# Loads of the first expert weights tied to softmax steps, images ahead of later weights, and routing by sorted maximum and index search

**Profiler page.** The page is one execution under the profiler, slowest core; times in us unless marked ns, Lnnn a source line. Parts: engine busy times, 40 slices in busy tenths (PEclk is TensorE's granted clock), DMA queues, the critical chain, the costliest instruction groups (busy, mean ns, idle before and its releaser), DMA issues. The chain is left out here.

```text
span 365.3 us, 8684 instructions
## 1 busy us (share of the span) xinstructions
PE 338.1 (93%) x3672; PEld 242.6 (66%) x3672; DVE 206.5 (57%) x643; ACT 98.1 (27%) x188; POOL 40.9 (11%) x87
## 2 busy tenths in 40 slices
PE   3899749999899998999999999999999999899895
PEld 3676336688677543957769586685986766776665
DVE  2927355489999896323333432334253548869854
ACT  1232613557544242010101101011003113332250
POOL 8503220201101102000000000000020111011100
PEclk9999976999999999999999999999999999999999
DMA  7959950000000000999549612000000000000005
GB/s 264 343 131 277 264 126 2 2 4 4 2 4 4 1 2 13 190 190 223 117 138 193 157 45 86 0 3 0 2 2 0 2 0 3 3 0 2 0 3 129
DMA packets 27043, 26.75 MB, mean 73 GB/s; under 512 B 4378, under 2 KB 23196, under 8 KB 27004
## 3 DMA queue, kind: packets, MB, share of 16 engines
q1 hardware_dynamic: 26108, 25.60, 29.2%
q10 hardware_dynamic: 896, 0.59, 0.7%
HBM read 24.91 MB, written 1.28 MB: 72 GB/s over the span
## 5 line engine op out<-in xcount | busy, mean ns | idle before, releaser
L706 PEld LDWEIGHTS banks<-sb_wo_sl,sb_attn_hidT_attn 128*128 128x128 f32 x384 | 62.2, 190 | 5.6 <-issue 4.9
L706 PE MATMUL banks<-sb_wo_sl,sb_attn_hidT_attn 128*128 128x192 f32 x384 | 64.5, 328 | 0.0
L1714 DVE COPY sb_w_tok_e_out<-banks 60x384 f32<-60x384 f32 x32 | 17.8, 555 | 49.8 <-PE banks L706 49.3
L1228 ACT ACTIVATE sb_attn_hidT_attn<-banks 128x480 f32<-128x480 f32 x24 | 13.7, 571 | 102.8 <-PE banks L693 102.8
L688 PE MATMUL banks<-sb_tok_xeT,sb_wi_sl 128*128 128x480 f32 x96 | 40.1, 567 | 1.1 <-ACT sb_tok_xeT L1213 1.1
L1704 DVE TENSOR_SCALAR sb_attn_hidT_attn<-banks 128x480 f32<-128x480 f32 x24 | 15.8, 658 | 27.8 <-PE banks L693 25.9
L688 PEld LDWEIGHTS banks<-sb_tok_xeT,sb_wi_sl 128*128 128x128 f32 x96 | 18.0, 190 | 18.9 <-issue 17.0
L472 PE MATMUL banks<-sb_tok_xeT 128*32 128x193 f32 (+1 forms) x512 | 25.7, 338 | 0.0
L472 PEld LDWEIGHTS banks<-sb_tok_xeT 128*32 128x32 f32 (+1 forms) x512 | 17.2, 112 | 6.7 <-issue 3.2
L693 PE MATMUL banks<-sb_tok_xeT,sb_wi_sl 64*128 64x480 f32 x96 | 21.5, 580 | 0.0
L599 PE MATMUL banks<-sb_w_v,sb_xrT 97*32 97x96 f32 x512 | 14.9, 269 | 4.7 <-issue 4.7
(11 more groups left out here) (240 smaller groups left out, 536.9 us busy)
## 6 DMA issues: line engine op xcount, KB each, us to landing
sb_wo_sl<-in_wo SPq DMA_DIRECT2D x8, 576.0 KB, 6.3
sb_tok_xeT<-in_xin SPq DMA_DIRECT2D x8, 448.0 KB, 5.2
sb_onehot_combT<-route_rows SPq DMA_DIRECT2D x6, 512.0 KB, 9.1
sb_wi_sl<-in_wi SPq DMA_DIRECT2D x8, 288.0 KB, 4.9
sb_wi_sl<-in_wi SPq DMA_DIRECT2D x24, 96.0 KB, 4.8
sb_xn<-route_rows SPq DMA_DIRECT2D x4, 512.0 KB, 11.2
sb_w_tok_e_out<-in_wtok SPq DMA_DIRECT2D x2, 960.0 KB, 7.4
sb_attn_hidT_attn<-route_rows SPq DMA_DIRECT2D x2, 512.0 KB, 12.1
```

The source lines that it names most:

```text
L706: mm = nc.tensor.matmul(PS[:, 4 + j // 2, j % 2 * D:(j % 2 + 1) * D], hidT[:, e % 2, f, j * 128:(j + 1) * 128], wo_sl[:, q, f], start=(f = ...
L1228: nc.scalar.activation(hidT[:, e % 2, f].rearrange("f (g c) -> f g c", g=PAIRS)[:, :, 0:CAP], PS[:, HID_BANKS[f], 0:SLOTS].rearrange("f (g ...
L1714: ve.tensor_copy(e_out[64 * (e % 2):64 * (e % 2) + CAP, hf * 4 + z:hf * 4 + z + 3:2, e // 2], PS[64 * z:64 * z + CAP, 4 + hf, 0:2 * D].rea ...
```

**Old kernel.**

- median of 3 runs: 368.13 us (367.56 to 368.33)
- the profiled execution: 367.08 us, span 365.3 us
- PE (TensorE matmul) busy: 338.1 us, 93%
- PEld (weight load) busy: 242.6 us, 66%
- DVE (VectorE) busy: 206.5 us, 57%
- ACT (ScalarE) busy: 98.1 us, 27%
- mean granted TensorE clock: 0.985
- HBM read: 24.91 MB
- DMA queue 8, kind instruction: 29 packets, 0.48 MB

**Reference program.**

```python
h = patch_embed(x)                       # 16 images, 64 tokens each, 3 x 16 x 16 patches with 4 shifted copies
h = concat([h, txt], axis=1)             # 16 x 96 tokens of 192
h = h + attention(layernorm(h))          # 12 heads of 8, softmax in four segments of 24 tokens
# mixture of experts, 8 experts, top 2, E = 8, D = 192, F = 768
logits = einsum('gsd,de->gse', layernorm(h), w_router)
probs = softmax(logits)
gate, idx = top_k(probs, 2)
mask = one_hot(idx_kf, E)                # first choices of all tokens, then second choices
prio = cumsum(mask, axis=1) * mask - 1   # slot of a token within its expert
dispatch = one_hot(prio_se, C)           # C = 60
expert_in = einsum('gsec,gsd->egcd', dispatch, xg)
hid = relu(einsum('egcd,edf->egcf', expert_in, wi))
expert_out = einsum('egcf,efd->egcd', hid, wo)
h = h + einsum('gsec,egcd->gsd', combine, expert_out)
h = h + linear_attention(layernorm(h))   # layer 1
h = h + soft_moe(layernorm(h))
```

**Patch.** The weights of experts 0 to 2 are sent as twelve pieces (four per expert, the second of them three transfers), each behind a count of `a_sub` from 3 to 11; the output weights of every expert come in two halves. The nine arrays of layer 1 move behind these pieces, so that images 6 and 7 directly follow images 4 and 5. On ScalarE the first copy of attention inputs and the two that follow it move ahead of the square of image load 7. The routing choice uses `max` (the eight logits of a token in falling order, one instruction per block of 128 tokens) and `max_index` (their positions, likewise), and one comparison of the first two positions with 0..7 for both choices. The three `max` instructions do not wait for each other, nor do the subtraction and the three `max_index`.

```diff
--- before.py
+++ after.py
@@ -6,6 +6,7 @@
 ALU = mybir.AluOpType
 ACT = mybir.ActivationFunctionType
 F32 = mybir.dt.float32
+U32 = mybir.dt.uint32
 AX_X = mybir.AxisListType.X
 AX_XY = mybir.AxisListType.XY
 
@@ -174,7 +175,8 @@
         r_exp = sb("r_exp", [128, TILES, E])
         r_sums = sb("r_sums", [128, 2, TILES])
         r_sum = sb("r_first_sum", [128, J, E])
-        r_top = sb("r_top", [128, 3, NB])
+        r_best = sb("r_best", [128, NB, 8])
+        r_at = sb("r_at", [128, NB, 8], U32)
         r_e = sb("r_e", [128, 2, NB, E])
         slot_of = sb("slot_of", [128, TILES, E])
         gate_of = sb("gate_of", [128, TILES, E])
@@ -262,17 +264,30 @@
                 sp.dma_start(x_k[:, q, 0:KT - 1], xin[n]).then_inc(sem(f"x_in{q}"), 16)
                 sp.dma_start(x_k[0:HALO2, q, KT - 1], xhalo[n]).then_inc(sem(f"x_in{q}"), 16)
 
+            def load_expert_part(e, part):
+                q = e % NW
+                if part == 0:
+                    sp.dma_start(wi_sl[0:HD, q, 0:F], wi[e, :, 0]).then_inc(sem(f"wexp_in{q}"), 16)
+                elif part == 1:
+                    sp.dma_start(wi_sl[HD:128, q, 0:F], wi[e, 0:128 - HD, 1]).then_inc(sem(f"wexp_in{q}"), 16)
+                    tail = wi[e, 128 - HD:HD, 1].rearrange("k (n z c) -> z k n c", z=2, c=128)
+                    for z in range(2):
+                        sp.dma_start(wi_sl[z * DT:(z + 1) * DT, q, F:].rearrange("k (n c) -> k n c", c=128),
+                                     tail[z]).then_inc(sem(f"wexp_in{q}"), 16)
+                else:
+                    fs = slice(FT // 2 * (part - 2), FT // 2 * (part - 1))
+                    sp.dma_start(wo_sl[:, q, fs], wo[e, :, fs]).then_inc(sem(f"wexp_in{q}"), 16)
+
             def load_expert(e):
-                q = e % NW
-                if e >= NW:
-                    sp.wait_ge(sem("eo_ps"), 2 * (e - NW) + 2)
-                sp.dma_start(wi_sl[0:HD, q, 0:F], wi[e, :, 0]).then_inc(sem(f"wexp_in{q}"), 16)
-                sp.dma_start(wi_sl[HD:128, q, 0:F], wi[e, 0:128 - HD, 1]).then_inc(sem(f"wexp_in{q}"), 16)
-                tail = wi[e, 128 - HD:HD, 1].rearrange("k (n z c) -> z k n c", z=2, c=128)
-                for z in range(2):
-                    sp.dma_start(wi_sl[z * DT:(z + 1) * DT, q, F:].rearrange("k (n c) -> k n c", c=128),
-                                 tail[z]).then_inc(sem(f"wexp_in{q}"), 16)
-                sp.dma_start(wo_sl[:, q], wo[e]).then_inc(sem(f"wexp_in{q}"), 16)
+                sp.wait_ge(sem("eo_ps"), 2 * (e - NW) + 2)
+                for part in range(4):
+                    load_expert_part(e, part)
+
+            def load_first_experts():
+
+                for piece in range(4 * NW):
+                    sp.wait_ge(sem("a_sub"), 3 + 3 * piece // 4)
+                    load_expert_part(piece // 4, piece % 4)
 
             sp.dma_start(ln_w[:], lnw).then_inc(sem("lnwb_in"), 16)
             sp.dma_start(ln_b[:], lnb).then_inc(sem("lnwb_in"), 16)
@@ -306,11 +321,6 @@
                          allow_slow_non_contiguous=True).then_inc(sem("attn0_in"), 16)
             load_images(4)
             load_images(5)
-            for dst, src in [(w_q1[:], wq1), (w_kv1[:], wkv1), (w_proj1[0:HD], wproj1),
-                             (w_proj1[HD:HD + 1, 0], bproj1.unsqueeze(0)), (slot_raw[:], slots),
-                             (l_scale[:], lscale.partition_broadcast(HD)), (w_down[:], wdown), (b_down[:], bdown),
-                             (w_up[:], wup)]:
-                sp.dma_start(dst, src).then_inc(sem("layer1_in"), 16)
             load_images(6)
             load_images(7)
             def store_routes():
@@ -335,8 +345,12 @@
                     for z in range(2):
                         sp.dma_start(dst[64 * z:64 * (z + 1)], rows[z, m].partition_broadcast(64)).then_inc(sem(f"routes_in{m}"), 16)
 
-            for e in range(NW):
-                load_expert(e)
+            load_first_experts()
+            for dst, src in [(w_q1[:], wq1), (w_kv1[:], wkv1), (w_proj1[0:HD], wproj1),
+                             (w_proj1[HD:HD + 1, 0], bproj1.unsqueeze(0)), (slot_raw[:], slots),
+                             (l_scale[:], lscale.partition_broadcast(HD)), (w_down[:], wdown), (b_down[:], bdown),
+                             (w_up[:], wup)]:
+                sp.dma_start(dst, src).then_inc(sem("layer1_in"), 16)
             store_routes()
             spread_routes(0)
             spread_routes(1)
@@ -682,7 +696,7 @@
 
             def expert_inner(e):
                 q = e % NW
-                pe.wait_ge(sem(f"wexp_in{q}"), 80 * (e // NW) + 80)
+                pe.wait_ge(sem(f"wexp_in{q}"), 96 * (e // NW) + 96)
                 for f in range(FT):
                     need(pe, ("hid_even", "hid_odd")[f % 2], FT // 2 * (e - 1) + f // 2 + 1)
                     nc.tensor.matmul(PS[:, HID_BANKS[f], 0:SLOTS], wi_sl[:, q, f * 128:(f + 1) * 128],
@@ -1291,10 +1305,10 @@
             squares(5)
             keep_squares(1)
             squares(6)
-            squares(7)
             act.wait_ge(sem("attn0_in"), 16 * ATTN0_DMAS)
             act.wait_ge(sem("pads_zero"), 1)
             keep_inputs(0)
+            squares(7)
             keep_reduced(0)
             keep_router_part(0)
             keep_squares(2)
@@ -1556,6 +1570,13 @@
                 ins.then_inc(sem("r_step"), 1)
                 ve.wait_ge(sem("r_step"), steps[0])
 
+            def step(ins):
+                steps[0] += 1
+                ins.then_inc(sem("r_step"), 1)
+
+            def settle():
+                ve.wait_ge(sem("r_step"), steps[0])
+
             def wide(x, n=NB):
                 return x.unsqueeze(2).to_broadcast([128, n, E])
 
@@ -1593,8 +1614,9 @@
             def choose_first(j):
                 lg = logits[:, J]
                 ve.wait_ge(sem("r_logit"), j + 1)
-                then(ve.tensor_reduce(r_top[:, 0], lg, AX_X, ALU.max))
-                then(ve.tensor_tensor(r_exp[:, NB * j:NB * j + NB], lg, wide(r_top[:, 0]), ALU.subtract))
+                for blk in range(NB):
+                    step(ve.max(r_best[:, blk], lg[:, blk]))
+                settle()
 
             def scale_routes(j):
                 own = r_exp[:, NB * j:NB * j + NB]
@@ -1603,19 +1625,15 @@
 
             def choose(j):
                 lg = logits[:, J]
-                rev = const("rev").unsqueeze(1).to_broadcast([128, NB, E])
-
-                def pick(src, best, dst):
-                    then(ve.tensor_tensor(r_e[:, 0], src, wide(best), ALU.is_equal))
-                    then(ve.tensor_tensor(r_e[:, 0], r_e[:, 0], rev, ALU.mult))
-                    then(ve.tensor_reduce(r_top[:, 1], r_e[:, 0], AX_X, ALU.max))
-                    then(ve.tensor_tensor(dst, r_e[:, 0], wide(r_top[:, 1]), ALU.is_equal))
-
-                pick(lg, r_top[:, 0], first_of(j))
-                then(ve.scalar_tensor_tensor(r_e[:, 1], first_of(j), -3e38, lg, ALU.mult, ALU.add))
+                step(ve.tensor_tensor(r_exp[:, NB * j:NB * j + NB], lg, wide(r_best[:, :, 0]), ALU.subtract))
+                for blk in range(NB):
+                    step(ve.max_index(r_at[:, blk], r_best[:, blk], lg[:, blk]))
+                settle()
+                both = [128, NB, 2, E]
+                then(ve.tensor_tensor(choice[:, j, 0:5:2].rearrange("t b (k e) -> t b k e", k=2),
+                                      const("iota")[:, 0:E].unsqueeze(1).unsqueeze(1).to_broadcast(both),
+                                      r_at[:, :, 0:2].unsqueeze(3).to_broadcast(both), ALU.is_equal))
                 ve.tensor_reduce(r_sum[:, j], first_of(j).rearrange("t b e -> t e b"), AX_X, ALU.add).then_inc(sem("r_choice"), 1)
-                then(ve.tensor_reduce(r_top[:, 2], r_e[:, 1], AX_X, ALU.max))
-                pick(r_e[:, 1], r_top[:, 2], second_of(j))
                 ve.tensor_tensor(choice[:, j, 1:4:2], choice[:, j, 0:3:2], choice[:, j, 2:5:2], ALU.add).then_inc(sem("r_choice"), 1)
 
             def place(j):
```

**Predicted.** Bound by TensorE and its feeding to about 70 us, VectorE's chain from 80 to 139 us, then TensorE alone. Savings of 7.7, 1.95 and 2.5 us sum to 12.1; less 1.5 given back: 357.5 us, range 352.5 to 363.0.

**After the run.** Change in run time: -3.1%.

The kernel after takes 355.2 us (median of 9 runs, 354.71 to 356.73) against 366.91 us before (10 runs, 364.0 to 368.33). The ratio is 0.969, 95% interval 0.966 to 0.9719: 3.1% faster, 11.7 us between the medians. The profiled execution took 355.53 us, its span is 353.3 us.

What follows compares the result with a forecast made beforehand.

Steps and rivals of the forecast that it cites:

- instructions fetched late behind the traffic: TensorE's 4.67 us idle before the remaining attention values, while weights of experts 0 to 2 fill the DMA engines; would go.
- the stall ends as the transfers end: Before the remaining attention values, TensorE's 4.67 us idle time was said to end when the expert weights' transfers end.
- The clock: Work from 52.9 to 62.2 us runs slower after the stall, an estimated 3 us; with the stall, 7.7 us would go.
- The input copy: TensorE's 1.95 us wait for ScalarE's first input copy goes: copy no longer behind load 7's square, images sooner.
- The routing choice: Four choices, each 2.87 us, become an estimated 1.7 us; 2.5 of 4.4 us counted, as TensorE idles little there.
- What was to be given back: 1.5 us expected lost where VectorE, which worked through the stall, becomes the pace and where pieces delay other fetches.
- The way to the other side: Pieces and layer 1's arrays among dense instruction streams cause three stalls with clock drops, 7.7 us each; about 380 us.

**Why the prediction was right, and the step that missed.**

**The main cause is a late block of instructions.** Of the 12.0 us between the two profiled executions (spans of 365.3 and 353.3 us), 7.6 are one stop of TensorE (4.2) and the slow clock behind it (3.4). Before, 3.5 MB of expert weights were queued as early as they could be, at a time when TensorE needed its next instructions. In the trace no instruction packet passes from 38 to 50 us; one passes at 50.6 us and TensorE, idle for 4.67 us, goes on at 52.9 us. With the same weights spread over softmax steps the packet passes at 44.0 us and the idle time is 0.44 us. Putting the weights back to one early batch, with every other part of the change kept, brought the stall back (5.57 us) and took the kernel to 362.5 us, ratio 0.986 to before against 0.969. Putting them into one later burst gave, in the profiled run, a stall of 2.74 us at a later place and 361.0 us; the four runs have a median of 359.2 us, two of them 356.6 and 357.4.

The prediction read the stall as instructions fetched late behind the traffic, and this held. That the early weights cause the stall is shown by the run that changed only their time. That what came late is TensorE's own instructions is inferred from the times: it restarts 2.4 to 2.6 us after the packet in the kernels before and after, with the weights in one early batch and with the routing choice alone changed, and 2.9 us after it with the later burst. One reading did not hold: that the stall ends as the transfers end. In the kernel before the two lie close together (DMA share 0.16 from 50 to 51 us, the last piece of the weights landed at 52.7 us, restart at 52.9 us), but with the weights in one early batch TensorE went on at 53.1 us while the DMA engines stayed full until 54 us.

**The clock.** It was said that the idle time lowers the clock and that this costs 3 us more, scaled from 64 patch matmuls (3.94 against 2.96 us) to all work from 52.9 to 62.2 us. That scaling gives 2.3 us, not 3 (a quarter of 9.3 us). It is too little because the 92 values matmuls at the front of the stretch lost more than a quarter: 4.05 against 2.30 us. Before, the granted clock is 0.72 from 48 to 53 us, where TensorE is busy for 0.33 us of 5, and 0.50 (its lower level, 1.2 GHz) from 53 to 60 us; at 61 us it is back at 1.00. Without the stall it stays at 1.00. The gain is 2.40 + 0.98 = 3.4 us between marks in the two traces. Both bursts brought the 0.50 back in their profiled runs. With the weights in one early batch the clock was back at 57 us already, and the slow stretch cost 1.7 us: the price is not fixed, and the 3.4 us hold for the profiled execution. The Trainium skill, "TensorE: Matmul & The Clock Gate", Part 1, has the clock follow how busy TensorE has been, with these two levels; by that rule the slow stretch stands behind the idle one, and the trace agrees: TensorE is idle from 48.3 us, and the granted clock is 1.00 until 50 us and 0.53 from 50 to 53 us.

**The input copy.** It was said that the 1.95 us wait for ScalarE's first copy goes, by the images' place and by the new order on ScalarE together. It went (2.17 us between marks). Either one would have been enough in the traces: with the order on ScalarE undone the copy still starts at 35.65 us (355.2 us in all), and with the arrays of layer 1 back ahead of images 6 and 7 it ends at 38.4 us, just ahead of the end of TensorE's patches (356.4 us in all). By itself, in the kernel before, neither was tried.

**The routing choice.** It was estimated at 1.7 us in place of 2.87 us, four times, and 2.5 us of this were counted (the difference is 1.17 us, 4.7 in all, and not 4.4). It takes 1.49 us, 1.38 us less each, 5.5 us in all, of which 2.2 us reach the first expert: it starts at 126.96 us, and at 129.18 us with the old choice and all else changed. The share of 2.5 was picked and not worked out; that it came so near is partly luck. What limits it shows in TensorE's waits for VectorE from 59 us to the first expert: 2.9 us with the old choice, 0.9 us with the new one. The rest of the 5.5 us met no wait of TensorE. With the choice alone changed the kernel took 365.8 against 367.5 us.

**What was to be given back.** The prediction took off 1.5 us for a VectorE that becomes the pace and for fetches that the pieces delay. This was the step that failed: it did not come. With the old choice kept and all else changed, the stretch from 59 us to the first expert lasts 70.63 us, against 70.64 before. The sum without the 1.5 us was 12.1 us, and the spans are 12.0 us apart. Its terms were 7.7 (measured 4.2 + 3.4 = 7.6), 1.95 (2.2) and 2.5 (2.2), where the stall was put too high by about as much as the clock too low. The forecast time, 357.5 us, is 2.3 us above the measured 355.2; of this 1.2 us is the start, 368.13 us from three runs where ten give 366.91, and 1.1 us is the saving, 10.6 us forecast and 11.7 measured.

A small give-back can still be in the traces. With the new choice this stretch takes 67.65 us where the choice alone was changed, 68.0 to 68.7 us in three kernels with spread weights, the kernel after among them (68.4), and 68.3 us with the weights in one early batch. The difference of 0.3 to 1.0 us goes with waits put down to issue. In the kernel after there are three, of 0.3 to 0.4 us, between 77 and 94 us, and none where the choice alone was changed; two of the three end 2.5 us after an instruction packet. These two are also there with the weights sent early, so the spread pieces are not their cause; what is stays open.

**The way to the other side**, three more stalls among the dense instructions, was real in kind: one later burst of the same bytes made one of 2.74 us. The six pairs of pieces made none above 0.4 us.

**What to carry to other kernels.**

When an engine stops with no wait that the profile can name, look at the instruction packets in the DMA view: if none passes while the data queues are full, and one passes shortly ahead of the restart, send the data later and see whether the stop goes. Tie loads that nobody needs yet to steps of the work, in several small lots: here 3.5 MB at once stalled TensorE at two different places, and lots of 0.6 to 1.2 MB did not. Count such a stall with its aftermath on TensorE's clock, here 3.4 us on top of 4.2 and 1.7 us in another run, and look for it again after every move of a load, since it followed the burst.

**What the runs showed that was not expected.**

- The end of the traffic is not what releases TensorE. With the weights in one early batch the instruction packet passed at 50.5 us and TensorE went on at 53.1 us, while the DMA engines were at share 1.06 until 53 us and 0.62 from 53 to 56 us.
- TensorE restarts only 2.2 to 2.9 us after the packet's record, in the seven profiled executions with such a stop; in the kernel after, 2.6 us pass and leave 0.44 us of idle time although hardly any other traffic is there (4 GB/s). In a kernel whose only difference is the old choice, the packet passes at 44.3 us and the timeline lists no gap.
- A burst may or may not cost a clock drop: the same kernel with one later burst took 356.6 and 357.4 us with a mean granted clock of 0.998, and 361.0 and 361.7 us with 0.989 and 0.991. The profile is of one of the latter; whether the former had a shorter stall or none was not seen.
- `max` and `max_index` on 8 values of 128 rows are cheap: 0.10 us per block for the first, and about 0.13 us per block for the second with its value load, when nothing waits in between.
